# Eleven layer norms of a four-layer block as one unrolled pipeline, with their scale, shift and token shift folded in

## The chip, the cores and the metric

The kernel runs on one core of a Trainium2 chip. Its engines work side by side, each through its own list of instructions, and meet on semaphores: TensorE (PE, with its weight loads as PEld), VectorE (DVE), ScalarE (ACT), GpSimd (POOL) and SyncE (SP), which issues the DMAs. The metric is the time of one execution in microseconds of device time, as the median of several runs.

## What is computed

A stack of four blocks on 8 sequences of 512 tokens with 128 features. Every mixing step is preceded by a layer norm without weights and followed by a residual addition:

```
def _layernorm(x, axis=-1, eps=1e-05):
    m = jnp.mean(x, axis=axis, keepdims=True)
    v = jnp.var(x, axis=axis, keepdims=True)
    return (x - m) / jnp.sqrt(v + eps)

x = x + _L0_attn_ref(_layernorm(x), ...)     # gated delta rule
x = x + _L0_ffn_ref(_layernorm(x), ...)      # frequency-domain product
x = x + _L1_attn_ref(_layernorm(x), ...)     # causal attention
x = x + _L1_ffn_ref(_layernorm(x), ...)      # 2 layers: local attention, GEGLU
x = x + _L2_attn_ref(_layernorm(x), ...)     # linear attention
x = x + _L2_ffn_ref(_layernorm(x), ...)      # 32 experts
x = x + _L3_attn_ref(_layernorm(x), ...)     # attention with rotation
x = x + _L3_ffn_ref(_layernorm(x), ...)      # 8 experts
```

Two of these steps normalize once more inside. The GEGLU half of each of the two layers of `_L1_ffn_ref` shifts tokens (the upper 64 features of a token are those of the token before it), normalizes, applies a scale and a shift and multiplies by `w1`:

```
h = shift_token(x)
mu = h.mean(-1, keepdims=True)
var = h.var(-1, keepdims=True)
h = (h - mu) / jnp.sqrt(var + 1e-05) * lg + lb
h = h @ w1 + b1
```

`_L3_ffn_ref` gets the normalized x, divides it by its root mean square, and adds it to its own result:

```
h = x * jax.lax.rsqrt(jnp.mean(x * x, axis=-1, keepdims=True) + eps) * norm_w
...
return x + out
```

## The kernel before

The state `xT` lies transposed in SBUF: 128 features on the partitions, 4096 tokens along the free dimension, sequence b in columns 512 b to 512 b + 511 (`cols(x, b)`). `xnT` holds the normalized copy. The program is a list of stages written one after another; each stage opens blocks, in which every engine gets its own list, and a block ends with a barrier of all engines. `clear` resets a stage's semaphores on GpSimd and is a barrier too. So no work of one stage lies beside work of the next.

`normalize` (line 63) is called eleven times, and its tiles carry the name of the call: l0an, l0fn, l1an, l1fn, l2an, l2fn, l3an and l3fn at the head of a stage, l1gn twice in `geglu`, and l3fm in `l3_ffn`. It runs a loop of two rounds over four sequences each. In a round TensorE multiplies four sequences by the centering matrix (line 85), ScalarE squares the four centered sequences out of PSUM (line 98) while VectorE copies them to `xnT` (line 113), TensorE multiplies the squares by a matrix of 1/128 (line 90), and ScalarE takes the logarithm of the variance plus eps (line 101). When both rounds are done, ScalarE turns all logarithms into reciprocal roots with an exponential, two sequences at a time (line 104), and VectorE multiplies them in (line 117). Before a function that the loaded table lacks, ScalarE has a table load; it bears the line of that function.

`add_normed` (line 120) adds `xnT` to `xT`, one half on VectorE and one on GpSimd. `l1_ffn` and `l3_ffn` call it; in `l3_ffn` it stands between two normalizations: the first gives the stage's input, `add_normed` makes the sum, and the second (l3fm, with an identity in place of the centering matrix) divides by the root mean square. After it `l3_ffn` loads its weights, scales `xnT` by `normw` on ScalarE (line 1833), and TensorE makes the gate products of the scaled columns (line 1846), which wait for each scaled sequence.

`geglu` (line 2406) first runs a block in which SyncE loads weights while VectorE and ScalarE copy and shift `yT` into `hT` (lines 2432 and 2437); then `normalize` in place on `hT`; then a block with one pass of ScalarE over all of `hT`, for scale and shift (line 2443); then the expert products (line 1653).

## Time and profile before

| | us |
|---|---|
| median of three runs | 3706.32 |
| lowest and highest run | 3698.08, 3710.34 |
| the profiled execution, whole | 3702.03 |
| its span, first to last instruction | 3700.3 |

| engine | busy us | share of the span |
|---|---|---|
| TensorE | 2800.3 | 76% |
| VectorE | 2064.8 | 56% |
| ScalarE | 1807.5 | 49% |
| GpSimd | 1136.9 | 31% |

The shares are means over stages that have different limits, so they do not tell what a change in one stage is worth. A stage is read from its own stretch of the timeline, between the barriers that bound it: which engine works without holes there, and who waits for it. A matmul in 32-bit floats leaves two records in the trace, so eight records are four matmuls. TensorE's granted clock is given as a share of 2.4 GHz; in this trace it is either 1.0 or 0.5 at any moment, and a stretch's number is a mean.

### The profile page before, as it was taken

The page shows a single profiled execution, that of the slowest core. Times are in us where ns is not written, and L with a number is a line of the kernel's source. Part 1 is how long each engine was busy: PE and PEld are TensorE (multiplying, and loading weights), DVE is VectorE, ACT ScalarE, POOL GpSimd, SP SyncE. Part 2 cuts the span into 40 slices and gives each one's busy share as a digit, 9 for nine tenths or more (in the row PEclk, how much of TensorE's full clock was granted, in tenths as well). Part 3 has the DMA queues.
Part 4 walks back from the last instruction along what each step waited for, and adds up shares of the span by engine and source line. Part 5 has one row for each costly group of instructions (what it writes and reads, how often), then busy time and mean ns, then how long its engine had stood idle before and what let it go on. Part 6 is the DMA issues. An engine that isn't in the chain of part 4 may idle for free. (4 is left out here: it accounts for less than half of the span.)

```text
span 3700.3 us, 48438 instructions
## 1 busy us (share of the span) xinstructions
PE 2800.3 (76%) x15580; PEld 1353.5 (37%) x15668; DVE 2064.8 (56%) x3806; ACT 1807.5 (49%) x3830; POOL 1136.9 (31%) x1089
## 2 busy tenths in 40 slices
PE   6878843568887788767888775659997698886787
PEld 3578811212222444432444433334442122222433
DVE  3663377357672566523666424455554488863577
ACT  5617465415566566643666544412223067776222
POOL 0150343124331788702888401150001422300000
PEclk8988966758798899978999888859998589998799
DMA  1041000042210000000000000000000322200000
GB/s 38 22 85 14 3 0 0 9 78 53 54 28 13 8 2 2 1 7 19 2 2 1 8 0 5 0 27 1 0 0 10 51 53 53 53 3 1 22 0 23
DMA packets 87307, 69.65 MB, mean 19 GB/s; under 512 B 42936, under 2 KB 80592, under 8 KB 86832
## 3 DMA queue, kind: packets, MB, share of 16 engines
q1 hardware_dynamic: 87088, 66.93, 9.0%
q8 instruction: 113, 1.85, 0.2%
q14 instruction: 106, 0.87, 0.1%
HBM read 47.51 MB, written 19.40 MB: 18 GB/s over the span
## 5 line engine op out<-in xcount | busy, mean ns | idle before, releaser
L1276 DVE TENSOR_REDUCE l3a_mx<-l3a_psa 128x1 f32<-128x512 f32 x512 | 320.3, 683 | 110.1 <-PE l3a_psa L1125 106.4
L1215 ACT ACTIVATE l3a_pt<-l3a_pss 128x512 f32<-128x512 f32 x512 | 270.4, 601 | 94.4 <-PE l3a_pss L1135 91.0
L1273 DVE CUSTOM_DVE_ANT_0 l1a_psa<-l1a_psa,l1a_maskw 128x384 f32<-128x384 f32 (+3 forms) x512 | 238.4, 519 | 126.2 <-PE l1a_psa L1125 124.4
L2142 PE MATMUL l1l_psm<-l1l_w,l1l_h 128*128 128x512 f32 x512 | 261.7, 636 | 35.2 <-POOLq L2359 33.7
L1215 ACT ACTIVATE l1a_pt<-l1a_pss 128x256 f32<-128x256 f32 (+3 forms) x512 | 189.8, 446 | 151.8 <-PE l1a_pss L1135 148.7
L2244 ACT ACTIVATE l1l_p<-l1l_pss,l1l_bias,l1l_rn 128x128 f32<-128x128 f32 x512 | 227.5, 454 | 34.2 <-DVE l1l_bias L2313 16.9
L1710 ACT ACTIVATE l2fx_sg<-l2fx_psa 128x512 f32<-128x512 f32 (+1 forms) x136 | 81.1, 597 | 242.1 <-PE l2fx_psa L1655 235.1
L2366 POOL TENSOR_TENSOR l1l_rn<-l1l_ss,l1l_half 128x16 f32<-128x16 f32 x64 | 187.1, 2924 | 10.0 <-issue 9.4
L2378 POOL TENSOR_TENSOR l1l_turnable<-l1l_prod 128x256 f32<-128x256 f32 x256 | 180.2, 725 | 30.8 <-issue 30.6
L2293 DVE TENSOR_REDUCE l1l_ss<-l1l_sq 128x8 f32<-128x512 f32 x128 | 87.4, 686 | 156.8 <-ACT l1l_sq L2227 156.5
L1125 PE MATMUL l3a_psa<-l3a_kst,l3a_qst 48*128 48x512 bf16 x512 | 145.4, 423 | 32.0 <-DMA l3a_kst<-l3a_scratch 25.3
L2303 DVE TENSOR_TENSOR l1l_prod<-l1l_psm,l1l_tables 128x1024 f32<-128x1024 f32 x128 | 156.7, 1224 | 15.8 <-issue 12.6
L1125 PE MATMUL l1a_psa<-l1a_kst,l1a_qst 48*128 48x384 bf16 (+3 forms) x512 | 127.7, 362 | 35.2 <-DMA l1a_kst<-l1a_scratch 21.9
L1757 DVE TENSOR_TENSOR l2fx_lt<-l2fx_sg,l2fx_psb 128x512 f32<-128x512 f32 x128 | 87.9, 687 | 114.1 <-PE l2fx_psb L1655 101.7
L1310 POOL TENSOR_SCALAR_AFFINE_SELECT l1a_pt<-l1a_pt 128x512 f32<-128x512 f32 x128 | 81.2, 634 | 228.8 <-ACT l1a_pt L1215 226.1
L1135 PE MATMUL l3a_pss<-l3a_qst,l3a_kst 50*128 50x512 bf16 x512 | 126.9, 398 | 24.8 <-ACT l3a_pt L1215 23.2
L1150 PE MATMUL l3a_pso<-l3a_pt,l3a_v 128*32 128x512 f32 x1024 | 139.9, 621 | 0.0
L1135 PE MATMUL l1a_pss<-l1a_qst,l1a_kst 50*128 50x256 bf16 (+3 forms) x512 | 114.4, 343 | 28.8 <-ACT l1a_pt L1215 23.3
L1677 PE MATMUL l2fx_pso<-l2fx_gated,l2f_wo 128*128 128x512 f32 x256 | 132.3, 597 | 2.6 <-DVE l2fx_gated L1764 2.6
L2390 POOL TENSOR_TENSOR l1l_p<-l1l_p,l1l_r 128x1024 f32<-128x1024 f32 x64 | 121.3, 1896 | 40.8 <-DVE l1l_r L2318 30.2
L2142 PEld LDWEIGHTS l1l_psm<-l1l_w,l1l_h 128*128 128x128 f32 x512 | 89.7, 194 | 120.6 <-issue 76.4
L1100 POOL MEMSET l3a_kst<- 128x12288 bf16 x1 | 10.3, 10342 | 373.0 <-POOLq L50 373.0
(531 smaller groups left out, 6417.3 us busy)
## 6 DMA issues: line engine op xcount, KB each, us to landing
l1a_scratch<-l1a_parts SPq DMA_DIRECT2D x8, 768.0 KB, 3.4
l1a_qst<-l1a_scratch SPq DMA_DIRECT2D x96, 64.0 KB
l1a_kst<-l1a_scratch SPq DMA_DIRECT2D x96, 64.0 KB
l3a_scratch<-l3a_parts SPq DMA_DIRECT2D x8, 768.0 KB, 3.5
l3a_qst<-l3a_scratch SPq DMA_DIRECT2D x96, 64.0 KB
l3a_kst<-l3a_scratch SPq DMA_DIRECT2D x96, 64.0 KB
l0t_w<-in_L_attn_toeplitz SPq DMA_DIRECT2D x32, 80.0 KB, 2.1
l_a_scratch<-l0d_tt SPq DMA_DIRECT2D x1, 2048.0 KB, 6.3
```

The source lines that it names most:

```text
L1125: pe.matmul(ps_a[:, (n * G + g) % RING, 0:width(qt)], qst[rows, s % NSTACK, i, qt * P:(qt + 1) * P], kst[rows, s % NSTACK, i, 0:width(qt)] ...
L1135: pe.matmul(ps_s[:, (n * G + g) % RING, q_from(kt):SEQ], kst[rows, s % NSTACK, i, kt * P:(kt + 1) * P], qst[rows, s % NSTACK, i, q_from(kt ...
L1150: mm = pe.matmul(ps_o[32 * g:32 * (g + 1), q_from(kt):SEQ], v[:, s % 2, kt, half * G + g, e, :, :].rearrange("p a d -> p (a d)"), pt[:, n ...
L1215: act.activation(pt[:, n % NPT, g, q_from(kt):SEQ], ps_s[:, (n * G + g) % RING, q_from(kt):SEQ], ACT.Exp, scale=SCALE).then_inc(exped, 1)
L1273: dve.tensor_tensor_reduce(ps_a[:, (n * G + g) % RING, 0:wd], ps_a[:, (n * G + g) % RING, 0:wd], maskw[:, SEQ - wd:], 1.0, -3e38, ALU.add, ...
L1276: dve.tensor_reduce(of, ps_a[:, (n * G + g) % RING, 0:wd], AX.X, ALU.max).then_inc(a_taken, 1)
L1677: pe.matmul(ps_o[:, r, :], O, gated[0:m, n % NBUF, :], start=(u == 0), stop=(u == NU - 1 and not more)).then_inc(out_done, 1)
L2142: mm = pe.matmul(ps, h[:, b % 2, first:first + P], w[:, part * INNER:(part + 1) * INNER], start=True, stop=True)
L2244: act.activation(p[:, n % 2, e, i, :], ps_s[:, e, i, :], ACT.Exp, bias=bias[:, n % 2, e, i:i + 1], scale=rn[:, n % 4, 2 * i + e:2 * i + e ...
L2303: dve.tensor_tensor(prod[:, which].rearrange("p a (h d) -> p a h d", d=D), ps.unsqueeze(1).to_broadcast([P, 2, H, D]), tables[:, qt, which ...
L2366: pool.tensor_tensor(rn[:, n % 4], ss[:, n % 4], half[:], ALU.pow).then_inc(rn_ready, 1)
L2378: tt = pool.tensor_tensor(out[:, :, u, :], straight[:, :, u, :], crossed[:, :, 1 - u, :], ALU.add)
```

## The change

`normalize` is written anew. There is no loop of rounds; all eight sequences are unrolled into a pipeline, with a lead of two sequences (`AHEAD`). Each engine's list goes by steps: TensorE centers sequence s and then takes the mean of the squares of sequence s - 2; ScalarE takes the logarithm of s - 2, the square of s and the exponential of s - 2; VectorE multiplies the centered values, straight from PSUM, by the reciprocal root of each sequence and writes `xnT`, so the copy out of PSUM is gone. Five banks of PSUM hold centered sequences and three hold variances. ScalarE's list begins with one explicit load of a table set that has square, logarithm and exponential.

Three options are added. With `scale`, the multiply also applies a factor per feature. With `shifted`, GpSimd makes the token-shifted copy, sequence by sequence, ahead of the centering. With `again`, the two normalizations of `l3_ffn` and the addition between them become one call: ScalarE takes two logarithms and two exponentials of the same variance, one for the product of both normalizations and one for the first alone; VectorE writes both products and GpSimd adds the second to `xT`.

`geglu` no longer copies, and has no pass for scale and shift: the scale goes into the multiply, and the shift into the biases. TensorE multiplies `lb` by the six weight tiles after the loads (six products of one column), and VectorE adds the results to `b_a` and `b_g`. `l3_ffn` loads `normw` in a block of its own before the normalization, and no longer scales `xnT` on ScalarE; the gate products wait for the loads instead.

```diff
-def normalize(nc, xT, xnT, c, name, eps, center=True):
+def normalize(nc, xT, xnT, c, name, eps, scale=None, shifted=None, again=None):
+    CENTERED, MEANS, RING = 5, 3, 4
+    AHEAD = 2
...
         @block.tensor
         def _(pe):
+            def center(b):
+                if shifted is not None:
+                    pe.wait_ge(h_ready, b + 1)
+                at_least(pe, c_taken, b - CENTERED + 1)
+                pe.matmul(ps_c[:, b % CENTERED, :], c["center"][:], cols(xT, b), start=True, stop=True).then_inc(centered, 1)
+
+            def mean(b):
+                pe.wait_ge(squared, b + 1)
+                at_least(pe, var_taken, b - MEANS + 1)
+                pe.matmul(ps_v[:, b % MEANS, :], c["mean"][:], sq[:, b % RING, :], start=True, stop=True).then_inc(var_ready, 1)
+
+            for at in range(NSEQ + AHEAD):
+                if at < NSEQ:
+                    center(at)
+                if at >= AHEAD:
+                    mean(at - AHEAD)
 
         @block.scalar
         def _(act):
+            def square(b):
+                act.wait_ge(centered, b + 1)
+                at_least(act, var_ready, b - RING + 1)
+                act.activation(sq[:, b % RING, :], ps_c[:, b % CENTERED, :], ACT.Square).then_inc(squared, 1)
+
+            def log(b):
+                act.wait_ge(var_ready, b + 1)
+                at_least(act, normed, b - RING + 1)
+                var = ps_v[:, b % MEANS, :]
+                if again is None:
+                    act.activation(rstd[:, b % RING, :], var, ACT.Ln, bias=epst[:, 0:1]).then_inc(logged, 1)
+                else:
+                    act.activation(rstd[:, b % RING, :], var, ACT.Ln, scale=1.0 + again[0], bias=epst[:, 1:2]).then_inc(logged, 1)
+                    at_least(act, once_ready, b - RING + 1)
+                    act.activation(rstd2[:, b % RING, :], var, ACT.Ln, bias=epst[:, 0:1]).then_inc(logged2, 1)
+
+            def root(b):
+                act.wait_ge(logged, b + 1)
+                act.activation(rstd[:, b % RING, :], rstd[:, b % RING, :], ACT.Exp, scale=-0.5).then_inc(rstd_ready, 1)
+                if again is not None:
+                    act.wait_ge(logged2, b + 1)
+                    act.activation(rstd2[:, b % RING, :], rstd2[:, b % RING, :], ACT.Exp, scale=-0.5).then_inc(rstd2_ready, 1)
+
+            act.add_instruction(mybir.InstLoadActFuncSet(name=nc.get_next_instruction_name(), act_func_set_id=LN_EXP_SQUARE))
             act.wait_ge(eps_set, 1)
+            for at in range(NSEQ + AHEAD):
+                if at >= AHEAD:
+                    log(at - AHEAD)
+                if at < NSEQ:
+                    square(at)
+                if at >= AHEAD:
+                    root(at - AHEAD)
...
+            for b in range(NSEQ):
+                centers = ps_c[:, b % CENTERED, :]
+                dve.wait_ge(rstd_ready, b + 1)
+                if scale is None:
+                    dve.tensor_tensor(cols(xnT, b), centers, rstd[:, b % RING, :], ALU.mult).then_inc(normed, 1)
+                else:
+                    dve.scalar_tensor_tensor(out=cols(xnT, b), in0=centers, scalar=scale[:], in1=rstd[:, b % RING, :],
+                                             op0=ALU.mult, op1=ALU.mult).then_inc(normed, 1)
+                if again is not None:
+                    dve.wait_ge(rstd2_ready, b + 1)
+                    at_least(dve, added, b - RING + 1)
+                    dve.tensor_tensor(once[:, b % RING, :], centers, rstd2[:, b % RING, :], ALU.mult).then_inc(once_ready, 1)
+
+        @block.gpsimd
+        def _(pool):
+            for b in range(NSEQ):
+                if shifted is not None:
+                    pool.memset(xT[64:P, bass.ds(b * SEQ, 1)], 0.0)
+                    pool.tensor_copy(cols(xT, b)[0:64, :], cols(shifted, b)[0:64, :])
+                    pool.tensor_copy(cols(xT, b)[64:P, 1:], cols(shifted, b)[64:P, 0:SEQ - 1])
+                    pool.drain().then_inc(h_ready, 1)
+                if again is not None:
+                    pool.wait_ge(once_ready, b + 1)
+                    pool.tensor_tensor(cols(xT, b), cols(xT, b), once[:, b % RING, :], ALU.add).then_inc(added, 1)
...
 def l3_ffn(nc, xT, xnT, c, t):
-    normalize(nc, xT, xnT, c, "l3fn", EPS)
-    add_normed(nc, xT, xnT)
-    normalize(nc, xnT, xnT, c, "l3fm", float(np.finfo(np.float32).eps), center=False)
...
+        with nc.Block() as block:
+            @block.sync
+            def _(sp):
+                sp.dma_start(normw[:], t["L3_ffn_norm_w"].unsqueeze(1)).then_inc(small, 16)
+                sp.wait_ge(small, 16)
+        clear(nc, ph.sems)
+        normalize(nc, xT, xnT, c, "l3fn", EPS, scale=normw, again=(float(np.finfo(np.float32).eps),))
...
-                    for b in range(NSEQ):
-                        act.activation(cols(xnT, b), cols(xnT, b), ACT.Copy, scale=normw[:]).then_inc(scaled, 1)
...
+                    pe.wait_ge(loaded, 16 * 11)
                     for k in range(NT):
-                        if k % TPS == 0:
-                            pe.wait_ge(scaled, k // TPS + 1)
...
+            @block.tensor
+            def _(pe):
+                pe.wait_ge(loaded, 16 * 8)
+                for n, weights in enumerate((wa, wb)):
+                    for u in range(U):
+                        mm = pe.matmul(ps_b[:, n * U + u:n * U + u + 1], weights[:, u, :], lb[:], start=True, stop=True)
+                mm.then_inc(b_ready, 1)
 
             @block.vector
             def _(dve):
-                dve.tensor_copy(hT[0:64, :], yT[0:64, :])
-                dve.memset(h3[64:P, :, 0:1], 0.0)
-
-            @block.scalar
-            def _(act):
-                act.copy(h3[64:P, :, 1:SEQ], y3[64:P, :, 0:SEQ - 1])
+                dve.wait_ge(b_ready, 1)
+                dve.tensor_tensor(b_a[:], b_a[:], ps_b[:, 0:U], ALU.add)
+                dve.tensor_tensor(b_g[:], b_g[:], ps_b[:, U:2 * U], ALU.add)
         clear(nc, ph.sems)
+        inner.close()
-        normalize(nc, hT, hT, c, f"l1gn{layer}", EPS)
-        with nc.Block() as block:
-            @block.scalar
-            def _(act):
-                act.activation(hT[:], hT[:], ACT.Identity, scale=lg[:], bias=lb[:])
+        normalize(nc, hT, hT, c, f"l1gn{layer}", EPS, scale=lg, shifted=yT)
```

How the order of instructions moves is seen on two engines. The first is ScalarE in the call l2fn, before (psc is the centered sequence in PSUM, psv its variance, sq the square, rstd the logarithm and then the reciprocal root):

```order
L98 ACTIVATE l2fn_sq<-l2fn_psc 128x512
L101 ISA
L101 ACT_TABLE_LOAD
L101 ACTIVATE l2fn_rstd<-l2fn_psv,l2fn_eps 128x512
...
L95 REGISTER_ALU
L95 COMPARE_AND_BRANCH
L104 ACT_TABLE_LOAD
L104 ACTIVATE l2fn_rstd<-l2fn_rstd 128x1024 x4
```

and the same place after the change:

```order
L129 ACT_TABLE_LOAD
L109 ACTIVATE l2fn_sq<-l2fn_psc 128x512 x2
L116 ACTIVATE l2fn_rstd<-l2fn_psv,l2fn_eps 128x512
L109 ACTIVATE l2fn_sq<-l2fn_psc 128x512
L124 ACTIVATE l2fn_rstd<-l2fn_rstd 128x512
```

Before, the functions stand in blocks with a load between them, and the exponentials behind the loop; now one load stands first, and logarithm, square and exponential follow one another in every step, the exponential of one sequence at a time.

The second is TensorE between the end of the local attention (l1l) and the normalization in `geglu`, before:

```order
L2198 MATMUL l1l_psm<-l1l_oT,l1l_wo 128x512 x4
L2048 UNCONDITIONAL_BRANCH
L79 UNCONDITIONAL_BRANCH
L82 UNCONDITIONAL_BRANCH
L82 ISA
L85 ISA
L85 MATMUL l1gn_psc<-l1g_ht,main_center 128x512
```

and after:

```order
L2249 MATMUL l1l_psm<-l1l_oT,l1l_wo 128x512 x4
L2099 UNCONDITIONAL_BRANCH
L2480 UNCONDITIONAL_BRANCH
L2485 MATMUL l1gb_psb<-l1g_lb,l1g_wa 128x1 x3
L2485 MATMUL l1gb_psb<-l1g_lb,l1g_wb 128x1 x3
L2470 UNCONDITIONAL_BRANCH
L85 UNCONDITIONAL_BRANCH
L91 MATMUL l1gn_psc<-l1g_ht,main_center 128x512 x3
L96 MATMUL l1gn_psv<-l1gn_sq,main_mean 128x512
```

The six one-column products now stand ahead of the first centering, in the block of the loads, and the first mean follows the third centering instead of the fourth.

## Rows read from the trace of the kernel before

**Rows 1.** Stretch table, call l0an: us, then busy PE, PEld, DVE, ACT, POOL, clock.

```profile
19.70:43.30 23.60, 14.05 (x32) 5.91 (x32) 9.94 (x13) 19.60 (x25) 0.00 (x0) 0.86 0.00 0
```

**Rows 2.** Timeline, l0an to the next stage: start us, us, engine, line, operation [idle before].

```profile
20.11 3.70 PE L85 MATMUL l0an_psc<-main_xT,main_center 128*128 x8 [1.98 <-DVEq L108]
...
26.07 2.42 ACT L101 ACTIVATE l0an_rstd<-l0an_psv,l0an_eps 128x512 f32 x4
...
29.81 2.06 ACT L98 ACTIVATE l0an_sq<-l0an_psc 128x512 f32<-128x512 f32 x4
...
35.67 1.28 ACT L104 ACT_TABLE_LOAD   x1
36.97 3.90 ACT L104 ACTIVATE l0an_rstd<-l0an_rstd 128x1024 f32<-128x1024 f32 x4
38.06 4.63 DVE L117 TENSOR_TENSOR main_xnT<-main_xnT,l0an_rstd 128x1024 f32<-128x1024 f32 x4 [5.03 <-ACT l0an_rstd L104]
43.28 0.33 SPq L153 DMA_DIRECT2D l0a_heads<-in_heads  x1
```

**Rows 3.** Timeline, call l2fn.

```profile
2379.49 6.43 PE L85 MATMUL l2fn_psc<-main_xT,main_center 128*128 x8 [2.17 <-DVEq L108]
...
2385.76 3.60 PE L90 MATMUL l2fn_psv<-l2fn_sq,main_mean 128*128 128x512 f32 x8
...
2400.18 4.63 DVE L117 TENSOR_TENSOR main_xnT<-main_xnT,l2fn_rstd 128x1024 f32<-128x1024 f32 x4 [5.03 <-ACT l2fn_rstd L104]
```

**Rows 4.** Line view, line 104, whole program: count, then min/median/max ns.

```profile
L104 ACT ACT_TABLE_LOAD  x11: 1283/1283/1283, 35.7 to 3414.6; - x11
```

**Rows 5.** Timeline of ScalarE: gated mix of l0_attn, and one copy in the local attention.

```profile
503.86 0.63 ACT L753 ACTIVATE l0g_osq<-l0g_mix 128x512 f32<-128x512 f32 x1 [4.08 <-DVE l0g_mix L907]
504.39 0.76 ACT L758 ACTIVATE l0g_lg<-l0g_psl,l0g_b,l0g_temp 128x512 f32<-128x512 f32 x1
505.06 0.62 ACT L763 ACTIVATE l0d_tt<-l0d_short 128x512 f32<-128x512 f32 x1
...
1300.37 0.58 ACT L2233 COPY l1l_v<-l1l_psm 128x512 f32<-128x512 f32 x1 [0.15 <-issue]
```

**Rows 6.** Timeline: GpSimd's shifted copy in the local attention, then geglu of layer 0.

```profile
1209.59 0.61 POOL L2357 COPY l1l_h<-main_xnT 64x512 f32<-64x512 f32 x1 [0.16 <-issue]
...
1602.93 5.60 PE L85 MATMUL l1gn_psc<-l1g_ht,main_center 128*128 x8 [8.93 <-DVEq L108]
...
1622.78 4.63 DVE L117 TENSOR_TENSOR l1g_ht<-l1g_ht,l1gn_rstd 128x1024 f32<-128x1024 f32 x4 [5.03 <-ACT l1gn_rstd L104]
1628.04 3.80 ACT L2443 ACTIVATE l1g_ht<-l1g_ht,l1g_lb,l1g_lg 128x4096 f32<-128x4096 f32 x1 [2.45 <-PEq L50]
...
1632.51 2.07 PE L1653 MATMUL l1g0x_psa<-l1g_ht,l1g_wa 128*128 x2 [13.62 <-PEq L2440]
```

**Rows 7.** Timeline: second load block of l0_attn, then the head of l3_ffn.

```profile
46.12 0.33 SPq L216 DMA_DIRECT2D l0i_w<-in_L_attn_Wq  x1
...
3363.19 0.06 DVE L109 MEMSET l3fn_eps<- 128x1 f32 x1 [1.60 <-PEq L50]
...
3388.57 4.49 POOL L131 TENSOR_TENSOR main_xT<-main_xT,main_xnT 128x2048 f32<-128x2048 f32 x1 [83.20 <-ACTq L122]
...
3422.41 0.36 SPq L1811 DMA_DIRECT2D l3f_normw<-in_L_ffn_norm_w  x1
...
3433.90 5.01 ACT L1833 ACTIVATE main_xnT<-main_xnT,l3f_normw 128x512 f32<-128x512 f32 x8 [14.08 <-DMA l3f_wo<-in_L_ffn_w2T]
...
3434.68 13.82 PE L1846 MATMUL l3g_psl<-l3f_gw,main_xnT 128*128 128x8 f32 x64 [21.56 <-ACT main_xnT L1833]
```

**Rows 8.** Stretch table: l0_ffn's products, and the experts of l3_ffn.

```profile
690.00:695.00 5.00, 3.78 (x4) 1.18 (x4) 1.69 (x3) 0.00 (x0) 0.00 (x0) 0.50 0.00 0
...
3480.00:3600.00 120.00, 106.90 (x261) 41.76 (x260) 99.01 (x147) 26.63 (x38) 0.00 (x0) 1.00 0.00 0
```

**Rows 9.** Timeline of TensorE, geglu's experts, between two rounds of their loop.

```profile
1675.73 2.07 PE L1653 MATMUL l1g0x_psa<-l1g_ht,l1g_wa 128*128 x2 [2.44 <-PEq L50]
```

More of the change, by code:

```diff
@@ L75, in normalize @@
         ctx.callback(clear, nc, ph.sems)
         block = ctx.enter_context(nc.Block())
+        var_taken = logged if again is None else logged2
+        c_taken = normed if again is None else once_ready
         @block.tensor
         def _(pe):
[L81 to L90 removed]
+            def center(b):
[12 more added lines that the diff above has]
+                    mean(at - AHEAD)
@@ L92, in _ @@
         @block.scalar
         def _(act):
-            act.wait_ge(eps_set, 1)
-            with act.Fori(0, NSEQ // U) as i:
-                for j in range(U):
-                    act.wait_ge(centered, U * i + j + 1)
-                    act.activation(sq[:, j, :], ps_c[:, j, :], ACT.Square).then_inc(squared, 1)
-                for j in range(U):
-                    act.wait_ge(var_ready, U * i + j + 1)
-                    act.activation(cols(rstd, U * i + j), ps_v[:, j, :], ACT.Ln, bias=epst[:]).then_inc(logged, 1)
@@ L102, in _ @@
-            act.drain()
-            for b in range(0, NSEQ, 2):
-                act.activation(cols(rstd, b, 2), cols(rstd, b, 2), ACT.Exp, scale=-0.5).then_inc(rstd_ready, 1)
+            def square(b):
[12 more added lines that the diff above has]
+                    act.activation(rstd2[:, b % RING, :], var, ACT.Ln, bias=epst[:, 0:1]).then_inc(logged2, 1)
@@ L106, in _ @@
+            act.wait_ge(eps_set, 1)
+            for at in range(NSEQ + AHEAD):
[5 more added lines that the diff above has]
+                    root(at - AHEAD)
         @block.vector
         def _(dve):
-            dve.sem_inc(copied, U)
-            dve.memset(epst[:], eps).then_inc(eps_set, 1)
-            with dve.Fori(0, NSEQ // U) as i:
-                for j in range(U):
-                    dve.wait_ge(squared, U * i + j + 1)
-                    dve.tensor_copy(cols(xnT, U * i + j), ps_c[:, j, :]).then_inc(copied, 1)
@@ L2415, in geglu @@
         b2, lg, lb = ph.sb("b2", [P, 1]), ph.sb("lg", [P, 1]), ph.sb("lb", [P, 1])
[L2416 removed]
+        loaded, b_ready = ph.sem("loaded"), ph.sem("b_ready")
+        inner = ExitStack()
+        ps_b = Phase(nc, inner, f"l1gb{layer}").ps("psb", [P, 2 * U])
         with nc.Block() as block:
```

43 lines of the change are left out of this document (16 added, 27 removed).

## The prediction

> **What bounds the kernel now.** The chain that ended last covers only the final store, so I read stage by stage. The profiled execution took 3702.03 us (span 3700.3), and the program is a string of stages with a barrier between them. What one stage costs is read between its barriers, and the change touches only the eleven `normalize` calls and what stands beside two of them.
>
> First the stretch table of one call, l0an [rows 1]: of 23.6 us ScalarE is busy 19.6 in 25 records, TensorE 14.05. The 25 are 8 squares, 8 logarithms, 4 exponentials and 5 table loads. Then its timeline [rows 2]: a load of 1.28 us stands before each change of function (the last one is shown), the next activation starts 0.01 us after it, and ScalarE runs without a hole to 40.9, long after TensorE is done; VectorE's last multiplies follow. From TensorE's first matmul (20.11) to the last multiply's end (38.06 + 4.63 = 42.69) it is 22.6 us. l1an and l1fn read alike (22.6 both). In l2fn [rows 3] the first four matmuls run at half speed (6.43 us for four, 3.60 for the next four), and the same stretch is 25.3; l0fn and l3an read 25.4, l2an 24.6. So TensorE's clock costs up to 3 us of a call, and ScalarE's loads and whole-tensor phases the rest.
>
> **Plain calls (7: l0an, l0fn, l1an, l1fn, l2an, l2fn, l3an).** Removed: four of five table loads, the copy out of PSUM, and the exponential and multiply as phases of their own. Added: two-step software pipelining. What is late next?
>
> TensorE: 16 matmuls of 3.60/4 = 0.86 us at full clock [rows 3], 1.72 per sequence.
> ScalarE per sequence: square 2.06 for four, so 0.49 apart; logarithm 2.42 for four, 0.58 apart [rows 2]; exponential on 512 columns, not in the trace: after a square of that shape from SBUF the next activation starts 0.53 later [rows 5], and half of the 1024-column form (3.90 for four, 0.95 apart) would be 0.48; I take 0.52. Together 1.59. Every one now waits for a semaphore, some for two, and a copy behind such waits shows 0.15 us of issue idle [rows 5]; for three activations I add between 0 and 0.45, and take 0.2, nearer the low end since the four squares of [rows 2] wait for one each and are still 0.49 apart. So 1.6 to 2.0, taken 1.8: ScalarE and TensorE are nearly level.
>
> A call, from TensorE's first matmul: three centerings and a mean end at 4 x 0.86 + 0.2 = 3.65; six steps with log, square, exponential at 1.8 = 10.8; two steps without a square at 1.3 = 2.6; last multiply and hop 0.8: 17.9 us (17.2 if TensorE's 1.72 paces it, 19.2 at 2.0). Where the clock starts at half, four matmuls cost 0.86 more each: 21.3. TensorE has no hole in that phase, because its half-speed step of 3.4 us is longer than ScalarE's, so the clock should rise as it did before. VectorE's one multiply of about 0.65 per sequence is hidden behind both.
> Gain: 3 x (22.6 - 17.9) + 3 x (25.4 - 21.3) + (24.6 - 20.4) = 14.1 + 12.3 + 4.2 = 30.6; TensorE no longer waits for VectorE's first instruction, some 0.15 a call: **31.6**. The single load runs while the first centering does; without that cover it would cost up to 1.28 a call. The freed 45 loads (55 executions to 10) would be 58 us alone, but ScalarE then meets TensorE, so only half of it shows.
>
> A rule is weighed here. The trace puts a load before the exponential in all eleven calls, straight after the logarithms [rows 2, 4]. The Trainium skill ("ScalarE: Activation LUTs", section "Table sets: the hidden batching unit") says that one set holds exp and ln, so that one load serves both; before does not use that, and the new program's order has one load per call. The same page ("What ACT_TABLE_LOAD costs") puts a switch at 2.66 us with its drain; the trace shows 1.28 and 0.01 to the next activation. By the page's figure the first square of the three warm calls would start later, by an estimate some 0.7 us each, and the sum would be 2 us worse.
>
> **geglu (2 calls).** Four edits, read from [rows 6]. (a) Removed: the affine pass. From the multiply's end (1622.78 + 4.63 = 1627.41) to the first expert product at 1632.51 it was 5.1 us; one barrier is left, 0.7 as from the affine's end (1631.84) to that product: -4.4. (b) The copies leave the load block. They were hidden by the loads, so nothing is won there; GpSimd now copies before the first centering. The same copies in the local attention take 0.61 us, 0.16 apart; a pair is 1.4 per sequence, under TensorE's 1.72, so only the first pair shows: with its memset 1.5 against 0.4 of today's entry, +1.1. (c) Added: six one-column products after the loads, which nothing hides. The nearest row is 64 records of [128x8] in 13.82 us, 0.216 each [rows 7]; 12 records are 2.6, plus two small additions and hops 0.5: +3.1. (d) The call itself: 1602.93 to 1627.41 = 24.5 (24.9 in layer 1) becomes 21.5, with a scaled multiply instead of a plain one: -3.2. Sum -3.4, **6.5 for both**. Bounds of (c): 1.3 at full clock to 5.
>
> **l3_ffn.** Before, from the first call's memset (3363.19) to the first weight load (3422.41): 59.2 us for two calls and the addition between them, in which GpSimd's half alone took 4.49 [rows 7]. After:
> - a block for `normw`: like l0a's (43.28 to 46.12 for two loads, less one issue of 0.4) [rows 2, 7], 2.5, plus entry 0.3;
> - clock at half at the start: 6.9 to the first mean;
> - ScalarE now has two logarithms and two exponentials: 2 x 0.58 + 0.49 + 2 x 0.52 = 2.7, with waits 2.95; six steps 17.7, two without a square at 2.3 = 4.6;
> - last multiply, GpSimd's addition (4.49/4 = 1.12 per sequence, hidden but for the last) and hops 2.1, barrier 0.6.
> Sum 34.7, gain 24.5. TensorE is busy 1.72 of 2.95 there and may fall back to half clock; then its step is 3.4, at most +3. Further: the first gate product no longer waits for the scaled copy (3433.90 to 3434.68, -0.75), and one load fewer is issued (-0.45). The other scaled copies were hidden by the gate products. **25.7.**
>
> **Sum.** 31.6 + 6.5 + 25.7 = 63.8. From the profiled 3702.0 that is 3638. The three runs lie at 3698 to 3710, median 3706.3, 4 us above the profiled one; I forecast **3640**.
>
> **Rivals.**
> 1. *ScalarE paces all.* If changing function or waiting on its own semaphore breaks the overlap, activations cost their whole 0.69, 0.60 and 0.62: 1.91 a sequence and more between dependent ones. Warm calls come to 20.3, cold ones to 23.9, l3fn's to 36.3. Gains: plain 13, geglu 1.5, l3 21: **3667**. For: every activation has another function than the one before. Against: a square, an affine pass and an absolute value in a row in [rows 5] start 0.53 and 0.67 after one another, with 0.63 and 0.76 of duration.
> 2. *TensorE's clock stays at half (slower).* In l0_ffn TensorE was busy 3.78 of 5 us at 0.50 granted clock (1.2 GHz) [rows 8]. If the pipeline's holes keep it there, 16 matmuls of 1.71 plus 2.6 make 29.9 a call: three lose 7.3, four lose 4.7, geglu's lose 5 each, l3 still gains 24: **3730**. It decides when some seven of the nine calls stay there. Against: in the half-speed phase the pipeline leaves TensorE no hole, and l3's experts hold 1.00 (2.4 GHz) at 107 of 120 us busy [rows 8].
> 3. *The next stage starts warm too.* TensorE idles 13.6 us before geglu's experts, whose first three products run at half speed (2.07 us for the pair) [rows 6]; after the change it idles about 4. Started at full clock they would save up to 3 us a layer, and a shorter cold phase in some calls a little more: **3630**. Against: after an idle of 2.4 us inside the experts the products also began at half speed [rows 9].
> 4. *The tables are still reloaded.* The order shows no load between the functions, so this is small: within 0.3%.
>
> **How the numbers follow.** Forecast (3640, by its bounds 3622 to 3660) 0.72; rival 1 0.13; rival 3 0.09; rival 2 0.04; rival 4 0.02. The range 3614 to 3670 takes in the forecast, rival 3 and rival 1 with the runs' own 4 to 8 us. Faster by over 0.3% (about what a measurement of this kernel can tell from no change): 0.94; within it 0.02; slower 0.04.
>
> **What would show it.** Right: one table load per call; a warm call at 17 to 19 us from first centering to last multiply, a cold one at 20 to 22; TensorE's records without holes in the first six microseconds, then ScalarE or TensorE waiting for the other by under 0.3 us; the stretch before l3's weight loads at 33 to 37; geglu's loads to first expert product at 32 to 35 against 36.3. Wrong: activations at 0.6 to 0.7 apart (rival 1), a granted clock of 0.5 through whole calls (rival 2), or a first centering in geglu that comes more than 6 us later than before.

## The result: 101 us faster in its first runs, 90 us over three sets of runs

The changed kernel took 3606.89 us (median of four runs, 3597.27 to 3613.80), the kernel before 3708.33 beside it: a ratio of 0.973, 95% interval 0.970 to 0.976. The forecast was 3640 with a range from 3614. The direction and the mechanism held; the gain, 101 us, was larger than the 64 to 66 forecast, and the time lies 7 us below the range. Two later sets of runs of the same kernel gave 3621.13 (ratio 0.978, 0.976 to 0.981) and 3611.92 (0.975, 0.972 to 0.978). So 80, 91 and 101 us, some 90 in the mean, is the gain to explain. Of the 21 us between the first set and the second, 7.5 are the medians of the kernel before, 3708.33 of four runs and 3700.78 of eleven.

The page of the changed kernel, in the profiled execution of 3606.9 us: span, then busy time of each engine.

```profile
span 3605.2 us, 47827 instructions
PE 2787.7 (77%) x15660; PEld 1346.5 (37%) x15660; DVE 2008.1 (56%) x3770; ACT 1731.6 (48%) x3809; POOL 1165.2 (32%) x1144
```

ScalarE lost 76 us of work, VectorE 57, GpSimd gained 28 (shifted copies, additions). None of these is the 95 us by which the span fell: that has to be read by stretches.

The stretch table of l0an and of l0fn, from the first matmul to the end of the last multiply (columns as in [rows 1]):

```profile
19.30:36.80 17.50, 14.24 (x32) 5.91 (x32) 5.65 (x10) 15.05 (x25) 0.00 (x0) 0.99 0.00 0
640.88:659.70 18.82, 15.73 (x32) 6.52 (x32) 5.66 (x10) 15.01 (x25) 0.00 (x0) 0.92 0.00 1
```

[rows 1] had ScalarE at 19.6 of 23.6 us and TensorE at 14.05. Now ScalarE has 15.05 and TensorE 14.24 of 17.5: they are level. The timeline of l0an shows how (two steps, then the end of the call; weight loads and means left out):

```profile
19.43 1.28 ACT L129 ACT_TABLE_LOAD   x1 [0.60 <-PEq L51]
19.47 2.81 PE L91 MATMUL l0an_psc<-main_xT,main_center 128*128 128x512 f32 x6 [1.48 <-PEq L51]
...
24.69 1.02 PE L91 MATMUL l0an_psc<-main_xT,main_center 128*128 128x512 f32 x2
24.89 0.69 ACT L116 ACTIVATE l0an_rstd<-l0an_psv,l0an_eps 128x512 f32<-128x512 f32 x1
24.90 0.69 DVE L148 TENSOR_TENSOR main_xnT<-l0an_psc,l0an_rstd 128x512 f32<-128x512 f32 x1 [5.17 <-ACT l0an_rstd L124]
25.48 0.59 ACT L109 ACTIVATE l0an_sq<-l0an_psc 128x512 f32<-128x512 f32 x1
25.96 0.63 ACT L124 ACTIVATE l0an_rstd<-l0an_rstd 128x512 f32<-128x512 f32 x1
26.41 1.02 PE L91 MATMUL l0an_psc<-main_xT,main_center 128*128 128x512 f32 x2
26.61 0.69 ACT L116 ACTIVATE l0an_rstd<-l0an_psv,l0an_eps 128x512 f32<-128x512 f32 x1
...
33.34 0.69 ACT L116 ACTIVATE l0an_rstd<-l0an_psv,l0an_eps 128x512 f32<-128x512 f32 x1
...
34.06 0.63 ACT L124 ACTIVATE l0an_rstd<-l0an_rstd 128x512 f32<-128x512 f32 x1
34.60 0.67 ACT L116 ACTIVATE l0an_rstd<-l0an_psv,l0an_eps 128x512 f32<-128x512 f32 x1
...
35.30 0.63 ACT L124 ACTIVATE l0an_rstd<-l0an_rstd 128x512 f32<-128x512 f32 x1
35.96 0.69 DVE L148 TENSOR_TENSOR main_xnT<-l0an_psc,l0an_rstd 128x512 f32<-128x512 f32 x1 [0.55 <-ACT l0an_rstd L124]
37.30 0.33 SPq L203 DMA_DIRECT2D l0a_heads<-in_heads  x1
```

A step lasts 1.72 us, from logarithm to logarithm (24.89 to 26.61) and from centering to centering (24.69 to 26.41). That is two matmuls of 0.86: TensorE sets the pace, without a hole, and each logarithm starts 0.20 us after the centering that follows its mean. The call runs from 19.47 to 36.65, 17.2 us against 22.6 in [rows 2], and 17.2 was what the forecast gave if TensorE paced it. In the two steps at the end, which have no square, the exponential reads the logarithm just before it and starts 0.72 and 0.70 us after it; such a step takes 1.3 us (33.34 to 34.60), as forecast. One load of 1.28 us is left, beside the first centering. Over the program ten such loads are left, one a call, where [rows 4] alone had eleven:

```profile
L129 ACT ACT_TABLE_LOAD  x10: 1283/1283/1283, 19.4 to 3296.4; - x10
```

In geglu of layer 0 the place of [rows 6] reads now:

```profile
1572.10 0.33 SPq L2477 DMA_DIRECT2D l1g_wa<-in_L_ffn_w1u  x1
...
1577.45 1.44 PE L2485 MATMUL l1gb_psb<-l1g_lb,l1g_wa 128*128 128x1 f32 x6 [7.02 <-DMA l1g_lb<-in_L_ffn_ln_b]
1578.76 1.42 PE L2485 MATMUL l1gb_psb<-l1g_lb,l1g_wb 128*128 128x1 f32 x6
...
1582.53 4.54 PE L91 MATMUL l1gn_psc<-l1g_ht,main_center 128*128 128x512 f32 x6 [2.36 <-POOLq L164]
...
1600.75 0.75 DVE L150 SCALAR_TENSOR_TENSOR l1g_ht<-l1gn_psc,l1g_lg,l1gn_rstd 128x512 f32<-128x512 f32 x1 [0.49 <-ACT l1gn_rstd L124]
1602.60 1.66 PE L1703 MATMUL l1g0x_psa<-l1g_ht,l1g_wa 128*128 x2 [3.69 <-PEq L51]
```

From the first load's issue to the first expert product it is 30.5 us (36.2 before). The call takes 19.0 (1582.53 to 1601.50) instead of 24.5; the six products cost 2.7 us and the additions after them 0.2, as forecast.

The head of l3_ffn, to set beside [rows 7] (one step of ScalarE alone in the middle):

```profile
3293.72 0.36 SPq L1845 DMA_DIRECT2D l3f_normw<-in_L_ffn_norm_w  x1
3296.47 4.30 PE L91 MATMUL l3fn_psc<-main_xT,main_center 128*128 128x512 f32 x6 [4.25 <-PEq L51]
...
3304.34 0.69 ACT L118 ACTIVATE l3fn_rstd<-l3fn_psv,l3fn_eps 128x512 f32<-128x512 f32 x1
3304.91 0.70 ACT L120 ACTIVATE l3fn_rstd<-l3fn_psv,l3fn_eps 128x512 f32<-128x512 f32 x1
3305.48 0.62 ACT L109 ACTIVATE l3fn_sq<-l3fn_psc 128x512 f32<-128x512 f32 x1
3305.96 0.66 ACT L124 ACTIVATE l3fn_rstd<-l3fn_rstd 128x512 f32<-128x512 f32 x1
3306.48 0.66 ACT L127 ACTIVATE l3fn_rstd<-l3fn_rstd 128x512 f32<-128x512 f32 x1
3306.99 0.72 ACT L118 ACTIVATE l3fn_rstd<-l3fn_psv,l3fn_eps 128x512 f32<-128x512 f32 x1
...
3325.12 0.36 SPq L1866 DMA_DIRECT2D l3f_gw<-in_L_ffn_gate_wT  x1
...
3336.05 2.30 PE L1897 MATMUL l3g_psl<-l3f_gw,main_xnT 128*128 128x8 f32 x10 [17.10 <-DMA l3f_wo<-in_L_ffn_w2T]
```

Here ScalarE paces, at 2.65 us a step (3304.34 to 3306.99). The five activations start 0.57, 0.57, 0.48, 0.52 and 0.51 after one another and leave nothing between them, though each has a semaphore to wait for.

### The profile page after: what moved, and what is told of

It is laid out like the page before. It is cut to its first block and busy times, and to the rows that moved or that the text cites. A ratio compares the mean times of both kernels' runs of the same rounds, so it can differ in the third digit from the quotient of the medians.

```text
span 3605.2 us, 47827 instructions
## 1 busy us (share of the span) xinstructions
PE 2787.7 (77%) x15660; PEld 1346.5 (37%) x15660; DVE 2008.1 (56%) x3770; ACT 1731.6 (48%) x3809; POOL 1165.2 (32%) x1144
## 5 line engine op out<-in xcount | busy, mean ns | idle before, releaser
L2354 DVE TENSOR_TENSOR l1l_prod<-l1l_psm,l1l_tables 128x1024 f32<-128x1024 f32 x128 | 156.7, 1224 | 15.9 <-issue 12.7
L1175 PE MATMUL l1a_psa<-l1a_kst,l1a_qst 48*128 48x384 bf16 (+3 forms) x512 | 129.5, 365 | 36.2 <-DMA l1a_kst<-l1a_scratch 25.0
L1185 PE MATMUL l3a_pss<-l3a_qst,l3a_kst 50*128 50x512 bf16 x512 | 125.7, 394 | 25.5 <-ACT l3a_pt L1265 23.2
L2441 POOL TENSOR_TENSOR l1l_p<-l1l_p,l1l_r 128x1024 f32<-128x1024 f32 x64 | 121.4, 1897 | 41.9 <-DVE l1l_r L2369 30.9
```

The source lines that it names most:

```text
L1175: pe.matmul(ps_a[:, (n * G + g) % RING, 0:width(qt)], qst[rows, s % NSTACK, i, qt * P:(qt + 1) * P], kst[rows, s % NSTACK, i, 0:width(qt)] ...
L1185: pe.matmul(ps_s[:, (n * G + g) % RING, q_from(kt):SEQ], kst[rows, s % NSTACK, i, kt * P:(kt + 1) * P], qst[rows, s % NSTACK, i, q_from(kt ...
L2354: dve.tensor_tensor(prod[:, which].rearrange("p a (h d) -> p a h d", d=D), ps.unsqueeze(1).to_broadcast([P, 2, H, D]), tables[:, qt, which ...
```

## Experiments

Times are medians beside runs of the kernel before in the same set; stretches are from the one trace of each run. A plain call is counted from its first matmul to the issue of the next stage's first load. Four accounts stand against each other in the expectations: A, the gain sits in the calls themselves; B, TensorE's half-clock phases fall by chance; C, part of the gain comes from the stages behind the calls; D, the pipelined call makes its own half-clock phase short.

**One part at a time.** Three kernels have the new code for the seven plain calls alone, for geglu alone, and for l3_ffn alone; the other calls keep the old function, so that both stand in the file under two names, for instance in e1_plain:

```
-    normalize(nc, hT, hT, c, f"l1gn{layer}", EPS)
+    normalize_phases(nc, hT, hT, c, f"l1gn{layer}", EPS)
```

> Only the seven plain calls are the new pipeline; geglu and l3_ffn with its two normalizations stay as before. Theory A (the gain sits in the calls themselves, and was under-forecast because the half-clock phase at a stage's start became shorter and a ScalarE step has no wait cost): seven calls give 43 to 45 us by the two traces, so about 3663 us; with the 8.6 us that stages without an edit gained between the two traces at most 3655. The forecast's own sizes: 31.6 us, so 3675. Theory B (the phases of TensorE's clock differ by chance from one execution to the next): the seven stretches from first centering to last multiply's end do not repeat those of the changed kernel (17.2 where it starts warm, 18.7 to 18.8 in l0fn, l2an and l2fn); some of them come out 1 to 3 us longer, and l0_ffn, l1_attn and l3_attn after them move the other way than in the changed kernel (there 5.0 and 6.5 us shorter, and 6.9 longer).

> Only geglu is new: shift on GpSimd, scale in the multiply, shift through six products, pipelined normalization. All other calls as before. Theory A: 5.6 us a layer, 11.3 in all, about 3696 us; from l1g_wa's first issue to the first expert product 30.5 us a layer against 36.3. The forecast's own sizes: 6.5 us and 32.8. Theory B: one of the two layers stays within 2 us of before, because its half-clock phase is as long as before (3.8 to 4.8 us instead of 3.1 to 3.7).

> Only the head of l3_ffn is new: normw loaded first, the two normalizations and the addition between them as one call. All else as before. Theory A: 31.6 us, about 3676 us; the stretch from normw's issue to the next loads 31.4 us, the ScalarE step 2.65 us. The forecast's own sizes: 25.7 us, 3681, with the stretch at 34.7 and the step at 2.95. Theory C (part of what the three edits gain comes from stages behind them that start with TensorE at full clock): e1, e2 and e3 together gain at least 8 us less than the whole change's 101; under A they add up to within 5 us of it.

Measured: e1_plain 3649.43 beside 3703.60, a gain of 54 us (ratio 0.985, 0.981 to 0.988, so 44 to 69); e2_geglu 3698.91, 5 us (0.999, 0.996 to 1.002, so -6 to 15); e3_l3 3682.03, 22 us (0.993, 0.991 to 0.995, so 18 to 32). Together 80 us. That is 21 less than 101, as theory C has it, but the later sets of the whole change gave 80 and 91, and the three bounds together leave some 18 us either way: the totals don't decide between A and C, and for geglu alone they don't even show a gain. One by one the medians miss A's sizes (54 us for the 43 to 45 expected of e1_plain, 22 for the 31.6 of e3_l3), though the bounds just take them in. The stretches are sharper: in e2_geglu the two layers take 30.3 and 30.9 us from issue to product (36.2 and 36.6 before), 11.7 us for theory A's 11.3; in e3_l3 it is 31.5 us from `normw`'s issue to the next loads, for A's 31.4; in e1_plain the seven calls take 132.3 us against 174.0. But theory B has a part there too: l0fn and l2fn of e1_plain took 19.9 us to the last multiply's end, where the changed kernel's first trace had 18.7.

What makes the totals wide is seen in e3_l3. Its trace lost 28 us in l1_attn, whose code and place are those of before. The stretch from l1_attn's first load to the next centering in e3_l3 (columns as in [rows 1]; 447.60 us at a granted clock of 0.77 in the kernel before):

```profile
723.90:1199.20 475.30, 383.23 (x2288) 115.32 (x2288) 269.02 (x1069) 215.33 (x577) 160.88 (x209) 0.69 0.21 42
```

The same stretch in the changed kernel:

```profile
702.50:1157.00 454.50, 354.33 (x2288) 110.81 (x2289) 268.73 (x1068) 215.06 (x577) 161.26 (x209) 0.76 0.21 44
```

The same 2288 matmuls, the same VectorE and ScalarE time, but TensorE was granted full clock for a smaller part of it. Where the half-clock stretches fall in l1_attn differs from execution to execution, and this one stage took 447.6 to 475.3 us in the traces of this study.

**Tables without the pipeline.** The old order of phases, with the one explicit load in front and no other:

```
+            act.add_instruction(mybir.InstLoadActFuncSet(name=nc.get_next_instruction_name(), act_func_set_id=LN_EXP_SQUARE))
             act.wait_ge(eps_set, 1)
             with act.Fori(0, NSEQ // U) as i:
```

> All eleven calls keep the old order of phases, but each begins with the one load of the set that has square, logarithm and exponential; the 44 other loads are gone, and nothing else is changed. The table account: a warm call loses the load ahead of the exponentials (1.28) and one ahead of the squares or logarithms that TensorE does not cover, so it takes 19.6 to 20 us from first centering to last multiply's end instead of 22.6; eleven calls give 30 to 35 us, about 3675. Its rival, that the loads were mostly hidden by the waits for TensorE's means: 1.3 us a call, 14 us, about 3693. Neither reaches the 17.2 us of the pipeline, so under both the pipeline's overlap is worth over half of the 101 us.

3680.15 us, 23 us faster (ratio 0.993, 0.990 to 0.995, so 18 to 38). A call that starts at full clock, l1an, takes 21.2 us instead of 23.2: 2.0 us, between the two accounts. l2an and l2fn take 2.3 less each, but there the half-clock phase was 0.65 us shorter too, which is 0.3. ScalarE's busy time in l1an fell by 4.6 us (19.46 to 14.88), and less than half of that shows. The timeline of e4_tables in l1an tells why, ScalarE alone:

```profile
710.17 0.60 ACT L100 ACTIVATE l1an_sq<-l1an_psc 128x512 f32<-128x512 f32 x1 [0.26 <-PE l1an_psc L86]
...
715.41 0.69 ACT L103 ACTIVATE l1an_rstd<-l1an_psv,l1an_eps 128x512 f32 x1 [0.17 <-PE l1an_psv L91]
716.18 3.90 ACT L106 ACTIVATE l1an_rstd<-l1an_rstd 128x1024 f32<-128x1024 f32 x4
```

With the loads gone it waits for every matmul (0.26, 0.17), and the exponentials, with VectorE's multiplies behind them, still stand after TensorE's end. So of the 6 us that a warm call lost from entry to next load, 2 are the tables; the rest is the overlap of the phases, with what goes with it (the copy out of PSUM gone, exponential and multiply one sequence at a time), and the entry. No run takes these apart.

**The entry.** In the changed kernel TensorE begins a call 0.5 us sooner after the stage ahead than before: in l0fn 0.79 us after VectorE's last instruction instead of 1.28. Two kernels look for the cause. In e6_early the kernel before no longer lets TensorE wait for VectorE there:

```
+            pe.sem_inc(copied, U)
...
-            dve.sem_inc(copied, U)
```

> The kernel before, with one edit: TensorE itself grants the four first copies, so that it no longer waits for VectorE's first instruction at the start of a call. The entry account: TensorE starts 0.5 us sooner in each of eleven calls (0.8 us after the stage ahead instead of 1.3), 5.5 us, about 3700. The forecast's size: 0.15 a call. For theory D the half-clock phases of l0fn, l2an, l2fn become 3 to 3.7 us instead of 4.1 to 5.6; under theory B they scatter as before.

In e9_unroll the two rounds of e4_tables are written out on TensorE, ScalarE and VectorE:

```
-            with pe.Fori(0, NSEQ // U) as i:
+            for i in range(NSEQ // U):
```

> The old order of phases with the single table load, as in e4_tables, but the two rounds are written out instead of looped; nothing else. The loop account of the entry (a list that begins with a loop starts later; TensorE's wait for VectorE, which e6_early took away without any gain, has no part in it): the first matmul of a call comes 0.8 to 0.9 us after the last VectorE instruction of the stage ahead instead of 1.3 to 1.4, and 11 calls give 5 us beside e4_tables: about 3675. The phases account (what is left of the gain is the overlap of the phases, not the loop): inside the call nothing changes, 21.2 us from the first matmul to the next stage's load in l1an. Its rival: the loop also delays the second round, and the call itself becomes 0.5 us shorter or more.

e6_early took 3711.49 us in a single run, within the spread of the kernel before (3687.84 to 3716.50). VectorE's last instruction of the stage ahead, and TensorE's first matmul of l0fn in it:

```profile
648.95 0.69 DVE L917 TENSOR_TENSOR main_xT<-main_xT,l0g_psy 128x512 f32<-128x512 f32 x1 [2.92 <-PE l0g_psy L737]
...
651.07 1.22 PE L86 MATMUL l0fn_psc<-main_xT,main_center 128*128 x1 [2.16 <-PEq L82]
```

It comes 1.43 us after VectorE (649.64), later than the 1.28 of before: taking the wait away won nothing, and the profile now names TensorE's own sequencer, at the loop's line 82. (The edit puts one more instruction at the head of TensorE's list; every plain call behind a stage starts 0.15 later, and that instruction may be the reason.) In e9_unroll the two stand like this:

```profile
645.70 0.69 DVE L919 TENSOR_TENSOR main_xT<-main_xT,l0g_psy 128x512 f32<-128x512 f32 x1 [2.92 <-PE l0g_psy L739]
...
647.33 1.19 PE L86 MATMUL l0fn_psc<-main_xT,main_center 128*128 128x512 f32 x1 [1.66 <-DVEq L110]
```

0.94 us, and 0.81 in l1an. The start of the loop was 0.35 of the 0.5. The other 0.15 lies between e9_unroll (0.94) and the changed kernel (0.79); the profile names VectorE's signal there, for which the new call no longer waits. Inside the call nothing changes (21.1 us for e4_tables' 21.2 in l1an), so the loop cost nothing else. The time, 3682.99 (gain 14 to 32), can't be told from e4_tables'; the 4 us of the loop's start in eleven calls are read from the stretches alone.

**ScalarE's slack.** One more exponential per sequence in the seven plain calls:

```
+                if spare is not None:
+                    act.activation(spare[:, b, :], cols(xT, b), ACT.Exp, scale=-0.5)
```

> The changed kernel with one more exponential of 128x512 per sequence in the seven plain calls (its output is not used). If activations of different functions that wait for semaphores cost no more than their spacing (theory A: the step is the larger of TensorE's 1.72 and ScalarE's 1.59), the step becomes 1.59 + 0.5 = 2.1 us and a warm call some 3.2 us longer, 20.4 from first centering to last multiply's end; seven calls 22 us, about 3629. With the forecast's 0.2 us of wait cost per step it is 2.3 to 2.4 us and a warm call 22: 34 us, about 3641. If ScalarE had real slack, nothing changes.

3651.29 us in a single run, 30 us above e0_again's median beside it. That misses both expected times, and it can't choose between 22 and 34 us where e0_again's own runs differ by 22; the stretches have to. The step, in l0an of e7_slack:

```profile
28.68 0.70 ACT L117 ACTIVATE l0an_rstd<-l0an_psv,l0an_eps 128x512 f32<-128x512 f32 x1
29.25 0.62 ACT L110 ACTIVATE l0an_sq<-l0an_psc 128x512 f32<-128x512 f32 x1
29.73 0.66 ACT L125 ACTIVATE l0an_rstd<-l0an_rstd 128x512 f32<-128x512 f32 x1
30.25 0.66 ACT L127 ACTIVATE l0an_spare<-main_xT 128x512 f32<-128x512 f32 x1
30.77 0.71 ACT L117 ACTIVATE l0an_rstd<-l0an_psv,l0an_eps 128x512 f32<-128x512 f32 x1
```

2.09 us from logarithm to logarithm, theory A's 2.1: four spacings of 0.57, 0.48, 0.52 and 0.52 and no cost of waiting. The warm call grew by 3.0 us (17.8 to 20.8), the seven by 23 on the changed kernel's mean. The 0.2 us of wait that the forecast put into each step is not there. Without the extra exponential ScalarE needs 0.57 + 0.48 + 0.52 = 1.57 us, so its slack in the changed kernel is some 0.15 us a step.

**The changed kernel twice more.**

> The changed kernel once more, for a second trace and more times. Theory B (where TensorE's half-clock phases lie is chance): the call from first centering to the next stage's load repeats within 0.2 us where the phase repeats (17.8 warm), but the phases move: l0fn, l2an and l2fn, half-clock for 3.1 to 3.3 us each in the first trace, come out anywhere between 0 and 6 us, and l1_attn (454.5 us in the first trace; 447.6 to 475.3 in the traces of the other kernels) and l3_attn differ by several us though nothing in them differs. The median then lies between 3600 and 3620. Theory D (the pipelined call by itself makes the phase short, since TensorE starts 0.5 us sooner): the three phases are 3.0 to 3.7 us again and l3an starts at full clock again.

> The changed kernel a third time, since its gain was 101 us (89 to 112) in the first job and 80 us (69 to 90) in the second. Theory B (the stretches themselves gain 83 us: plain calls 42, geglu 11.4, l3's head 29.5, as means over all traces; the rest is where TensorE's half-clock phases fall in an execution): 3600 to 3630, a gain of 75 to 95 us, with seven plain calls at 131 to 140 us together and the untouched stages scattered by some 10 us. If the first job was right, 95 to 105 us again, and the untouched stages are some 10 us shorter than in every trace with the old calls.

3621.13 and 3611.92 us: 80 and 91 us faster than before beside them. By stretches, in us:

| | before | after | e0_again | e10_third |
|---|---|---|---|---|
| seven plain calls | 174.0 | 130.8 | 133.8 | 131.4 |
| geglu, issue to product, both | 72.9 | 61.4 | 61.5 | 62.0 |
| l3_ffn, first centering to gate products | 71.1 | 39.6 | 40.6 | 41.0 |
| l0_ffn behind its call | 29.2 | 24.2 | 24.3 | 24.3 |
| l1_attn behind its call | 447.6 | 454.5 | 456.9 | 464.0 |

The stretches with an edit repeat within 3 us in these three traces. Neither theory on the clock holds as stated. Some half-clock phases nearly repeat (by the granted clock, l0fn 2.8 to 3.5 us, l3an none), others move. The first 6 us of l0fn and l2fn in e10_third, clock in the third column from the end:

```profile
641.70:647.70 6.00, 6.00 (x10) 2.62 (x11) 0.12 (x2) 3.01 (x4) 0.00 (x0) 0.71 0.00 0
2342.70:2348.70 6.00, 6.00 (x14) 2.73 (x15) 0.69 (x3) 4.70 (x7) 0.00 (x0) 1.00 0.00 1
```

and the same two in e1_plain, where the plain calls are the same code:

```profile
643.70:649.70 6.00, 6.00 (x8) 2.57 (x9) 0.12 (x2) 2.41 (x3) 0.00 (x0) 0.56 0.00 0
2350.20:2356.20 6.00, 6.00 (x8) 2.66 (x9) 0.12 (x2) 2.42 (x3) 0.00 (x0) 0.54 0.01 3
```

l0fn begins with 3.5 us at half clock in one and 5.3 in the other, l2fn with none and 5.5; in the first trace of the changed kernel l2fn had 3.1. So the pipelined call does not make its phase short (theory D falls), and an old call need not have a long one: l3an, 5.8 us at half clock in the kernel before, had none in e3_l3 with the old code.

**A version that is faster.** The changed kernel leaves the loads of geglu, of `normw` and of l3_ffn bare in blocks of their own. In e8_loads they are issued inside the normalization's block; VectorE's first multiply waits for the scale, the six products stand behind the last mean and write into a centered bank that is free by then:

```
+        if loads:
+            @block.sync
+            def _(sp):
+                for n, (dst, src) in enumerate(loads):
+                    sp.dma_start(dst, src).then_inc(loaded if n else factor_in, 16)
+                sp.wait_ge(loaded, 16 * (len(loads) - 1))
...
+            if loads:
+                dve.wait_ge(factor_in, 16)
```

> On top of the changed kernel: the load block ahead of geglu's normalization and the one for normw are gone; their loads are issued inside the normalization's block, VectorE's first multiply waits for the scale alone, the six products stand behind the last mean, and seven of l3_ffn's eleven loads go with normw. If these loads are the uncovered part that the change left: 8 us less a layer of geglu (from the first issue to the first centering 10.4 us before, 2.2 after), 2.8 us less for normw and 10 us less between l3's loads and the first gate product: 29 us, about 3578. The rival: 1.5 MB beside the l3 normalization, or the waits for the scale, slow the pipeline, and half of it is given back: about 3592.

3584.13 us (ratio to before 0.968, 0.966 to 0.971), 37 us under e0_again in the same set of runs. The head of l3_ffn in it:

```profile
3295.30 0.36 SPq L117 DMA_DIRECT2D l3f_normw<-in_L_ffn_norm_w  x1
3295.34 5.12 PE L92 MATMUL l3fn_psc<-main_xT,main_center 128*128 128x512 f32 x6 [1.88 <-PEq L51]
...
3324.88 9.32 PE L1908 MATMUL l3g_psl<-l3f_gw,main_xnT 128*128 128x8 f32 x43 [6.69 <-PEq L51]
```

From `normw`'s issue to the gate products it is 29.6 us instead of 42.3, and the step stays at 2.7: the weights beside it slow nothing. geglu, from its first load's issue to the first expert product, takes 9.0 and 8.2 us less in the two layers. That is 30 us for the 29 expected; the other 7 lie within what medians of one kernel differ here (e0_again and e10_third are 9 us apart). In the trace of e8_loads the seven plain calls, whose code is unchanged, took 138.7 us instead of 130.8 to 133.8: TensorE stood at half clock for 24.3 us in the first 8 us of each, taken together, where the three traces above have 9.3 to 15.3.

## Why the prediction was too small

**Direction and mechanism: right.** One load per call, TensorE and ScalarE level, VectorE and GpSimd hidden behind them, no stall that took the gain back. Rival 1 did not come (in full steps the spacings stay at 0.48 to 0.59), nor rival 2 (no call stays at half clock), nor rival 4. The forecast's own signs show the miss in size: a call that starts at half clock takes 18.6 to 20.0 us (20 to 22 expected), geglu's loads to product 30.5 to 31.3 (32 to 35), the stretch before l3's weight loads 31.4 to 32.8 (33 to 37).

**The sum: 64 us forecast, 85 measured by stretches.** I take the mean of the changed kernel's three traces against the mean of four traces with the old code in the stretch concerned (before, e6_early and two of the single-part kernels):

- The weighed rule: one load of 1.283 us serves square, logarithm and exponential of a call, as the program's order had said. The Trainium skill ("ScalarE: Activation LUTs", section "Table sets: the hidden batching unit") says that one set holds exponential and logarithm; the trace agrees. The first square of l0an starts 0.02 us after the load (19.43 to 20.73). By the 2.66 us that the Trainium skill gives for a switch with its drain ("ScalarE: Activation LUTs", section "What ACT_TABLE_LOAD costs") that square would have come, by an estimate, at 22.1; the trace does not bear this out.
- Plain calls: 45 us, forecast 31.6. The seven took 173.4 us in the old traces and 132.0 in the new, 41.4 less, and the entry gives 0.5 each. Three terms were mis-sized. A call at full clock gains 5.4, not 4.7, because the step is TensorE's 1.72 and not 1.8: the 0.2 us for waits, taken from one idle gap of a copy in [rows 5], is nothing in the full steps of e7_slack and of l3 (4.9 us in seven calls). The entry is 0.5, not 0.15 (2.5 us): the start of the loop, 0.35, was not in the sum. And the new calls' half-clock phases cost 4.6, 7.6 and 5.2 us to the last multiply's end, 5.8 in the mean, where the forecast carried over 3.4 us for each cold call (12.7 by its sum; 6.9 us). The old calls lost 10.1 on average, near the 10.4 of the trace that [rows 2, 3] come from. From the last multiply to the next load the new calls lose 0.6 us in all.
- geglu: 11.4 us, forecast 6.5 (its terms, 3.4 a layer, make 6.8). Terms (b) and (c) held together, 3.7 us for 4.2; (a) gained 4.0 in the first layer and 3.5 in the second, for 4.4. Term (d) failed: the call went from 24.5 to 19.0 us, not to 21.5, for the same two reasons, step and phase.
- l3_ffn: 29 us, forecast 25.7. From first centering to gate products 70.5 became 40.4, less 1.5 for the later start behind `normw`. The step is 2.65, not 2.95: the wait term again, 1.8 us in six steps. The first mean was done 5.2, 5.7 and 6.6 us after the start in the three traces, not 6.9, by a shorter phase.

The shorter phases are not a property of the new call: in e8_loads, with the same plain calls, they cost 12.1 us, as much as forecast, and 7.0 in e1_plain. That they were short in the three traces is in part luck, and why a phase is long or short in an execution stays open.

**The rest, the 85 us against 80, 91 and 101.** Rival 3 had a part of it. l0_ffn behind its call takes 24.2 to 24.3 us in the three traces against 27.7 to 29.2 in four with the old code, and geglu's expert stages are 1.1 and 1.6 us shorter in the mean: some 6 us, which would make 91. For l0_ffn the granted clock shows where it comes from. Behind the call, before and after (columns as in [rows 1]):

```profile
675.01:704.18 29.17, 16.49 (x29) 6.92 (x29) 6.06 (x9) 0.84 (x4) 0.00 (x0) 0.59 0.06 17
```

```profile
660.48:684.66 24.18, 13.01 (x28) 5.94 (x29) 6.01 (x8) 0.74 (x4) 0.00 (x0) 0.72 0.07 19
```

The matmul records that begin there are 28 in every trace, but the clock stood at half for 13.7 us in the three traces and for 20.0 to 23.9 in the four; half of the difference, 3.2 to 5.1 us, is about the time won. Runs in between are in between: e1_plain and e8_loads, with the new call, 25.9 and 25.2 us with 15.3 and 15.0 at half clock; e4_tables and e9_unroll 25.8 and 25.9 with 15.3 and 17.8. So the time goes with the clock; that the shorter call ahead is what moves the clock is argued, as no run changes it alone. Why the first set of runs gained 101 and the second 80 is not settled: 7.5 us are the medians of before, the runs' mean granted clock goes with their time (0.877 to 0.880 in the first set, 0.867 to 0.876 in the second), and no edit lies between them; the second and the third set ran on different chips, which no run separates from the rest.

**The step that failed** is a matter of sizes: those for states of the machine (a wait's cost, the half-clock phase at a start) were read from single rows and carried into every call, nearly all on the low side of the gain, and the range took them as bounds. The largest is the half-clock phase at a call's start, 12.7 us in the plain calls by the sum and 5.8 measured in the three traces; next are the 0.2 us of waiting in each step, which measured nothing (4.9 us in plain calls, 1.8 in l3), the loop's start (2.5) and the stages behind the calls, put at nothing (some 6). By the forecast's own terms a step at TensorE's 1.72, which it had as its lower end (4.9 us, and 1.8 in l3), and calls without a half-clock phase (12.7 in plain calls, 3.2 in l3, 6.8 in geglu) come to 29 us: with the runs' own 4 to 8 the range's lower end would have been near 3605 instead of 3614. Which set of runs is asked matters too: 3621 of e0_again lies in the stated range, 3612 and 3607 below it.

## What to carry to other kernels

When phases of a loop over independent tiles take turns on two engines, unrolling with a lead of two pays up to the point where the slower engine has no hole; its busy time per tile (here 1.72 us) is the forecast, and waits that are satisfied in time added nothing here; only at the end, where an exponential needs the logarithm just before it, does the full 0.70 us show. A table load removed from an engine that waits anyway was worth under half its time (2.0 of 4.6 us a call). Once the compute is short, look at what the barriers leave bare: loads that only the end of a block needs can be issued inside it, which was worth another 30 us here.

## What the runs showed of the hardware

- One stage of unchanged code, l1_attn, took 447.6 to 475.3 us at granted clocks of 0.77 to 0.69, with the same work on all other engines; whole runs of one kernel differed by up to 41 us (e2_geglu, 3677 to 3719) along with their mean clock (0.871 to 0.858).
- A list that begins with a loop made TensorE's first matmul come 0.35 us later than the same work written out (l0fn, 1.28 us after the stage ahead in e4_tables, 0.94 in e9_unroll).
- Activations of 128x512 with alternating functions out of one loaded set start 0.48 to 0.59 us apart, with waits for semaphores that are already set among them; one that reads the result of the activation just before it starts 0.70 to 0.72 us after it.
- Activation durations in l3's call grow from 0.69 to 0.84 us while their spacing stays 0.57: a longer record there did not mean a slower engine.
